# Planning four expert tiles a slot from the first window's opening, with an earlier fetch of its heads

### What is the reference?

```python
kv = jnp.einsum('bhil,bhjl->bijhl', k_, v_)            # k = v = ctx
y = jnp.fft.irfft(kv_f * kernel_f, n=fft_size)[..., :L]
out = y + kv * D[None, None, None, :, None]
out = jnp.einsum('bijhl,bhil->bjhl', out, q_)          # q = layernorm(x)
x = x + out
...
h = layernorm(x)
routing_weights = softmax(h / norm(h) @ router_w)
rw, selected = top_k(routing_weights, 2)               # then normed to sum 1
for e in range(8):
    out = out + combine[:, e, None] * (h @ Wa[e] @ Wb[e])
x = x + out
```

### Which lines change?

Two lines of the plan. Slots have eight positions from `opens(0)`, slot 19, and not from slot 32, and up to slot 32 two heads may be fetched in a slot, not one.

```diff
 def positions(s):
 
-    return 8 if s >= H else 6
+    return 8 if s >= opens(0) else 6
...
     while j < H:
         some = []
-        while j < H and len(some) < (1 if s <= H else 4) and done_slot(window_of_head(j)) < s:
+        while j < H and len(some) < (2 if s <= H else 4) and done_slot(window_of_head(j)) < s:
             some.append(j)
             j += 1
         table.append(some)
```

### What did one profiled run look like?

How to read it: one execution, slowest core, us unless ns; L and a number is a source line. 1 busy time by engine, 2 the same in 40 slices (tenths; PEclk the granted TensorE clock), 3 DMA queues, 4 the chain that set the end, 5 groups by cost and what they waited for, 6 DMA issues and landing times.

```text
span 721.0 us, 11431 instructions
## 1 busy us (share of the span) xinstructions
PE 624.2 (87%) x3321; PEld 483.5 (67%) x3321; DVE 543.9 (75%) x1094; ACT 355.5 (49%) x925; POOL 196.7 (27%) x200
## 2 busy tenths in 40 slices
PE   3898887988988987899999999999899975999950
PEld 2677665766767765677777777777687754667630
DVE  2899998999999999978888888888884425500354
ACT  4465344454444634355566555544344742656630
POOL 1000063035107106100420034001500277500754
PEclk9999999999999999899999999999999997999995
DMA  8356566325326234644564446443663499999998
GB/s 264 101 160 188 148 200 230 108 93 181 114 93 219 84 92 139 227 153 149 183 224 151 137 138 239 138 137 124 219 190 103 164 358 385 378 333 320 354 359 311
DMA packets 95563, 142.20 MB, mean 197 GB/s; under 512 B 8912, under 2 KB 45392, under 8 KB 95504
## 3 DMA queue, kind: packets, MB, share of 16 engines
q1 hardware_dynamic: 84976, 107.50, 45.7%
q0 software_dynamic: 10240, 33.56, 12.4%
q10 hardware_dynamic: 288, 0.41, 0.3%
HBM read 85.79 MB, written 55.66 MB: 196 GB/s over the span
## 4 chain that ended last, share of the span: by engine, by line
PE 44%; DVE 26%; DMA 9%; POOL 9%; issue 7%; SPq 3%; ACT 1%; POOLq 0%; DVEq 0%; ACTq 0%
PE y L700 25%; PE h_ps L766 5%; PE o_ps L785 5%; DVE weighted L935 4%; POOL pair L483 4%; POOL qs L483 4%; DVE weighted L932 4%; PE xg_ps L748 3%; DVE pair L894 2%; DVE qs L901 2%; PE m_ps L724 2%; DVE weighted L921 2%; DMA xg<-sorted_rows 2%; DMA weighted<-in_x_turned_dram 2%; DVE weighted L937 2%
## 5 line engine op out<-in xcount | busy, mean ns | idle before, releaser
L700 PE MATMUL y<-pair,toep 128*128 128x320 f32 (+1 forms) x1280 | 344.3, 413 | 17.5 <-DVE weighted L921 6.6
L700 PEld LDWEIGHTS y<-pair,toep 128*128 128x128 f32 x1280 | 233.4, 192 | 77.1 <-issue 15.4
L442 POOL TENSOR_TENSOR rstd<-ve,minus_half 128x2 f32<-128x2 f32 (+3 forms) x25 | 21.2, 848 | 367.9 <-DVE ve L857 367.7
L766 PEld LDWEIGHTS h_ps<-wa,xg_turned 128*128 128x128 f32 x680 | 86.9, 195 | 42.1 <-issue 42.1
L766 PE MATMUL h_ps<-wa,xg_turned 128*128 x680 | 94.5, 283 | 3.5 <-ACT hidden_turned L591 3.1
L785 PE MATMUL o_ps<-wb,hidden_turned 128*128 x170 | 91.3, 620 | 0.8 <-ACT hidden_turned L591 0.8
L467 POOL DMA_INDIRECT sorted_rows<-xn,slot_of x64 | 81.2, 1269 | 31.7 <-issue 17.1
L921 DVE TENSOR_TENSOR weighted<-y,qs 128x320 f32<-128x320 f32 x128 | 62.1, 485 | 27.9 <-PE y L700 25.8
L1104 DVE SCALAR_TENSOR_TENSOR x<-pair,share,x 128x512 f32<-128x512 f32 x32 | 24.0, 752 | 71.6 <-DMA pair<-outputs,out_of 71.1
L519 ACT COPY weighted<-weighted 128x288 f32<-128x288 f32 x64 | 28.3, 442 | 91.6 <-DVE weighted L921 91.6
L597 ACT COPY yo<-o_ps 128x512 f32<-128x512 f32 x85 | 49.7, 584 | 40.3 <-PE o_ps L785 31.8
(11 more groups left out here) (112 smaller groups left out, 774.6 us busy)
## 6 DMA issues: line engine op xcount, KB each, us to landing
xg<-sorted_rows SPq DMA_DIRECT2D x85, 256.0 KB, 4.3
outputs<-yo SPq DMA_DIRECT2D x85, 256.0 KB, 3.8
c_in<-in_c_t_dram SPq DMA_DIRECT2D x32, 352.0 KB, 4.7
x<-in_x_t_dram SPq DMA_DIRECT2D x32, 256.0 KB, 5.1
weighted<-in_x_turned_dram SPq DMA_DIRECT2D x32, 256.0 KB, 3.2
out_dram<-x SPq DMA_DIRECT2D x32, 256.0 KB, 4.5
toep<-padded_taps SPq DMA_DIRECT2D x31, 256.0 KB, 4.0
sorted_rows<-zeros SPq DMA_DIRECT2D x31, 256.0 KB, 4.4
```

The lines of the kernel that those rows point to most:

```text
L700: product = pe.matmul(y_ps[no % YB][:, 0:hi - lo], toep[:, h % 2, (r - n) * P:(r - n + 1) * P], pair[:, h % 2, n, lo:hi], start=(n == 0), ...
L766: product = pe.matmul(h_ps[:, 0:RANK], xgt[:, n * P:(n + 1) * P], wa_flat[:, bass.ds(offsets[t] + n * RANK, RANK)], start=(n == 0), stop=( ...
```

### How fast was the old version?

| what | value |
|---|---|
| time, median of 3 runs | 722.57 us (721.12 to 724.04) |
| the profiled execution, time and span | 722.78 us, span 721.0 us |
| granted TensorE clock, mean | 0.967 of full speed |
| PE busy | 624.2 us, 87% |
| DVE busy | 543.9 us, 75% |
| ACT busy | 355.5 us, 49% |
| POOL busy | 196.7 us, 27% |
| HBM traffic | 85.79 MB read, 55.66 MB written |

### What was expected?

The prediction took TensorE to bound slots mixing tiles with convolutions, and GpSimd's issuing and full DMA the end. Convolutions about 18 us longer against some 17 us from the tail made +1 to +2 us: 724 us, range 714 to 734.

### What happened to the run time?

Slower: a run takes 2.1% more time than it did.

The changed kernel takes 738.53 us (median of 4 runs, 736.61 to 739.33) against 721.98 us for the kernel before: ratio 1.0207, 95% interval 1.017 to 1.0243. It is 16.6 us slower; the forecast was 724 us, 714 to 734.

The account below looks back on a forecast made before the run.

Parts of the forecast that it names:

- 18 us in the convolutions: Convolution phase, to near 579 us: fourth tiles and TensorE left idle in two empty slots make it end about 18 us later.
- 17 us from the tail: Tail after the convolutions: 42 tiles instead of 46 give 9.4 us, six heads' fetches leaving give 7; some 17 us back.
- TensorE is the limit from slot 19 on: Slots mixing tiles with convolutions: TensorE bounds them, busy 49.2 of 50 us, against VectorE's 43.4.
- Ten fourth tiles at 2.36 us, less 3 us where slots with routing wait for VectorE: Slots 19 to 27 and 31: a fourth tile each costs 23.6 us, less about 3 us in routing slots.
- The emptied slots give back little, 2 us: Slots 29 and 30 lose three tiles each; VectorE limits the return to about 2 us in slot 30, little in 29.
- Slot 31 costs one more tile: Slot 31 gets a fourth tile, priced at 2.36 us like those in slots 19 to 27.
- Six heads' fetches out of the crowded stretch are worth 7 us: Tail from 584.3 us: first 32 fetches cost TensorE about 19 us, 20 would cost 12, a gain of 7.
- From the second window's fetch the end takes 54 us and stays: From the second window's fetch at 666.6 us, GpSimd's issuing and the full DMA set the end: 54 us, unchanged.
- The other side, 716 us: Tail bound by bytes saves 15 us, slack fills, convolutions grow only 12 us: 716 us; faster by over 0.5% had 0.27.

### Why was the prediction wrong?

What happened: the change finished window 0's tiles three slots sooner, and paid for nine fourth tiles at full price in slots 19 to 27, where TensorE was the limit (busy 49.2 of 50 us). The stretch from slot 18 to slot 28 grew from 186.5 to 207.8 us. The tiles that this took out of slots 29 and 30 gave back 3.0 us between slot 28 and slot 30, because VectorE sets those slots once they are empty (from slot 29 to 30 busy 19.6 of 21 us, TensorE 13.7 at a granted clock of 0.84). The tail had only four tiles fewer. That is the main cause of the 16.6 us: with the same tail, and window 0's tiles spread so that no slot was empty, the kernel took 729.3 us where it took 738.0 us with the two empty slots (both without early fetches). Those 8.7 us are over half of the loss. The forecast had most of this cost: 18 us in the convolutions, where the stages show 22. It missed mainly because it set 17 us from the tail against it, and the tail gave back 8.

- **TensorE is the limit from slot 19 on.** Right. With four tiles it was busy 49.9 of 50 us.
- **Ten fourth tiles at 2.36 us, less 3 us where slots with routing wait for VectorE.** This term was too small. 2.36 us is a tile's price behind another tile in the tail. Between convolutions a fourth tile lengthened a slot from 18.37 to 20.99 us, that is 2.62 us. The two slots with routing, in which VectorE also picks the experts of four heads, still grew, by 1.5 us each. Nine slots grew by 21.3 us, where ten tiles and the deduction made 20.6, and nine of them 18.2.
- **The emptied slots give back little, 2 us.** Right in kind: 3.0 us up to the middle of slot 30.
- **Slot 31 costs one more tile.** Too small. From the middle of slot 30 to slot 32 the stage grew by 3.7 us, although slot 30's own tiles had gone. The early fetches and their additions to x are 1.7 us of it: without them it was 37.5 us, not 39.2. Slot 31 also began with no tile ready: TensorE waited 3.5 us for VectorE and then 0.95 us for the first rows. In all the convolutions ended 22 us later (24.5 by the two first profiles, of which 2.5 us lie before slot 19, where a second profile of the kernel before had them too), where 18 were forecast.
- **Six heads' fetches out of the crowded stretch are worth 7 us.** This is the step that failed most. I took the lost time there as proportional to the number of fetches, 19 us for 32; no row shows the 19 us, and TensorE was idle for 13.9 of the 105.1 us. Above 2.36 us a tile, the stretch from slot 32 to the second window's fetch held 105.1 - 31 x 2.36 = 31.9 us before and 94.7 - 27 x 2.36 = 31.0 us after. With all 32 fetches put back it held 94.6 - 27 x 2.36 = 30.9 us (737.99 us in all). Only eight of the twelve fetches really left the stretch, as GpSimd had to wait for buffers and issued the last four in it. At the forecast's rate eight are worth 4.7 us, and moving them back cost nothing. The tail gave back 10.4 us, nearly all of it the four tiles (9.4 us), and not 17.
- **From the second window's fetch the end takes 54 us and stays.** It took 56.9 us. GpSimd reached the last window's heads and waited 5.7 us for their outputs, where it had waited 4.2 us for VectorE at that place before. The last tile's output matmuls began 31.4 us after the second window's fetch, not 28.6. In the three kernels with a shortened tail and no early fetch this stage was 58.4 to 59.8 us, so part of what a shorter tail gives is lost again here. Why the last tile fell back against the fetch, no run shows.
- **The other side, 716 us: a tail bound by bytes alone, whose slack fills, and convolutions only 12 us longer.** It did not come. The convolutions grew by 22 us, and the stretch to the second window's fetch gave back 10.4 us where this side wanted 15. Its slack did not fill: the DMA engines were at 0.92 of their time there before and after (326 and 320 GB/s).

The sum by measured stages is 21.3 - 3.0 + 3.7 - 10.4 + 2.4 = 14.0 us, and 16.5 with the 2.5 us before slot 19 in the first profile, which is the difference of the spans (737.5 - 721.0). The medians differ by 16.6 us, so about 2.6 us of those have no stage of their own; the run-to-run spread is as large (721.1 to 724.0, and 736.6 to 739.3).

The granted clock of 0.84 in 527 to 569 us is a price of its own that the forecast left out. Before the change the same slots had 0.93 in slot 29 and 1.00 behind it. TensorE ran part of that stretch at the lower of its two levels, after waits for VectorE, and at 1.00 on both sides of it, where it was busy for 21.0 of 21 and 16.3 of 17 us. The Trainium skill, "TensorE: Matmul & The Clock Gate", part 1, "The HAM clock gate", says that the clock goes between 2.4 GHz and 1.2 GHz by how busy TensorE has been; the trace agrees with that, at 13.7 of 21 us busy. How many us of the loss are the clock's, apart from the waits themselves, no run here separates. It does not explain what filling the empty slots saved: all matmuls together were busy 631.2 us with the two empty slots and 632.5 us without them (624.2 and 626.5 us in two profiles of the kernel before).

What was left after the empty slots were filled, 6.7 us, is mostly the opening of a new window with nothing ahead: nearly the same plan, with window 0's last tile in front of window 1 and one tile more in the tail, took 724.8 us, not 729.3. Against the kernel before (723.9 us beside it) that is no difference. So pulling tiles from the tail into the convolutions was worth nothing even when it was done without holes: a fourth tile cost 2.6 us between convolutions and gave 2.4 us in the tail.

### What carries over to other kernels?

Where one engine is the limit in two stages, work moved from one to the other is paid once more at the first stage's price, and the gain is only what the second releases; count the slots that the move empties, find which engine sets an empty slot, and count as gain only the time down to that engine's own. A region of work that opens with a table, clearing writes and an in-order queue needs a piece of old work in front of it. And do not price a crowded stretch in proportion to one kind of its transfers: here 8 of 32 fetches left it and it did not become shorter. Look also whether work planned earlier can run earlier: with two buffers, four of twelve early fetches were no earlier than the tail.

### What did the runs show of the hardware?

- A fourth tile between convolutions cost 2.62 us, against 2.36 us in a row of tiles, at a granted clock of 1.00. It is not that each of its steps is dearer there: turning the rows, turning the hidden layer, the outputs and the hidden layer took 0.44, 0.11, 0.86 and 0.89 us, 2.30 in all. But once in each of these slots the hidden layer's eight matmuls follow the outputs of a tile with no convolution just before them, and took 1.15 us behind a gap of 0.06 us, 0.32 us more. Why they do was not tried. In the chain of the changed kernel, the slow group and one of the others:

```profile
392.82 0.86 PE o_ps L785 x2
...
393.75 1.15 PE h_ps L766 x8
...
397.28 0.89 PE h_ps L766 x8
```

- A fourth tile in slot 29, where the second window's table is made, cost nothing: from slot 28 to slot 30 the run with four tiles from slot 29 took 42.8 us, the kernel before, with three, 43.8 us.
- One kernel can reach the same point of its program 2.5 us apart in two profiles (295.7 and 298.2 us in slot 18), so stages are best compared from a mark behind the start.
